# A decoder layer: gates of the first four groups made by token and transposed on TensorE, with the first and fifth turn in another order

## What was changed

For groups 0 to 3 the forget and input gates are projected token by row. ScalarE reads the sums from PSUM and applies each token's scale (made by GpSimd in `gate_scales`) within the tanh and the silu; the gate product is made by token on VectorE; TensorE then transposes both results with eight 128x128 transposes each, and the forget step and the scans read the transposed results from PSUM. `rescale_f` and `rescale_i` remain for groups 4 to 7. The 16 subtractions that make the low parts of the expert matrices go six, five, five over turns 1 to 3 (six, six, four before), three of each five ahead of the gates. Weight sums go to TensorE earlier, half of `places` runs ahead of the first accumulating DMA, the first slot is transposed into another bank ahead of the first-stage residual, and in turns 4 and 5 several steps are reordered: the slot's transpose and low part later, the last two accumulating DMAs later, the split of the factors later.

```diff
...
+def by_token(g):
+
+    return g <= MERGE
+
+
+def rescaled(g):
+
+    return 2 * (g - MERGE - 1)
+
...
+                def gate_scales(g):
+                    i = g % 2
+                    pool.wait_ge(s.x_mc, g + 1)
+                    after(pool, s.tanh, 2 * (g - 1))
+                    after(pool, s.silu, 2 * (g - 1))
+                    for k, m in enumerate((W_F, W_I)):
+                        if g == 0:
+                            pool.wait_ge(s.wscale, 2 * m + 2)
+                        pool.tensor_scalar(x_gate[:, i, k, :], x_mc[:, i, :], w_deq[:, m:m + 1], None, ALU.mult
+                                           ).then_inc(s.x_gate, 1)
...
                 power_x(0)
                 power_x(1)
                 fill_events()
+                number_slots()
                 weight_ready(W_F)
-                number_slots()
                 open_slots()
                 weight_ready(W_I)
+                gate_scales(0)
                 weight_ready(W_G)
+                places(late=False)
                 add_factor(1)
-                places()
+                places(late=True)
+                gate_scales(1)
                 scale_g(0)
                 power_x(2)
...
+                        power_1(p - 1)
                         add_factor(3)
-                        power_1(p - 1)
...
+                    if by_token(g + 1):
+                        gate_scales(g + 1)
                     number_rows(p)
 
...
-                add_factor(6)
...
+                    token_of_row(n)
                     if turn == MERGE + 1:
-                        add_factor(7)
-                    token_of_row(n)
+                        add_factor(6)
...
                     scatter_rows(p)
+                    if turn == MERGE + 1:
+                        add_factor(7)
...
                 def max_row(g):
-                    act.wait_ge(s.mcb, g + 1)
-                    after(act, s.di, 2 * (g - 1))
-                    a.activation(mc_row[:, g % 2, :], bank_c[:, 0:GW], ACT.Copy).then_inc(s.mce, 1)
+                    act.wait_ge(s.mcb, g - MERGE)
+                    after(act, s.di, rescaled(g - 1))
+                    a.activation(mc_row[:, g % 2, :], (bank_z if g == MERGE + 1 else bank_c)[:, 0:GW], ACT.Copy
+                                 ).then_inc(s.mce, 1)
+
+                def tanh_by_token(g, j):
+                    act.wait_ge(s.zf, GT * g + j + 1)
+                    act.wait_ge(s.x_gate, 2 * g + 1)
+                    after(act, s.tt, 2 * g)
+                    after(act, s.ii, GT * (g - 1) + j + 1)
+                    a.activation(flat(t_ch[:, j, :, :]), (bank_a, bank_b)[j][:], ACT.Tanh,
+                                 scale=x_gate[:, g % 2, 0, j:j + 1]).then_inc(s.tanh, 1)
+
+                def silu_by_token(g, j):
+                    act.wait_ge(s.zi, GT * g + j + 1)
+                    act.wait_ge(s.x_gate, 2 * g + 2)
+                    after(act, s.it, 2 * g)
+                    a.activation(flat(i_ch[:, j, :, :]), (bank_c, bank_tr)[j][:], ACT.Silu,
+                                 scale=x_gate[:, g % 2, 1, j:j + 1]).then_inc(s.silu, 1)
+
+                def forget_by_token(g, c):
+                    act.wait_ge(s.tt, 2 * g + c + 1)
+                    after(act, s.scan, 4 * (g - 1) + 2 * c + 2)
+                    a.activation(flat(f_ch[:, c, :, :]), (bank_a, bank_b)[c][:], ACT.Copy, bias=0.5, scale=0.5
+                                 ).then_inc(s.fe, 1)
...
                 def high_h(n):
                     high(n, bank_tr, h_hi, s.th, s.y, s.thh)
@@ -640,22 +692,20 @@
                     square_x(g, 1)
                 weight_sum(W_F)
                 x_by_channel(0)
-                max_row(0)
                 weight_sum(W_I)
                 weight_ready(W_F)
                 weight_sum(W_G)
                 weight_ready(W_I)
-                tanh_f(0, 0)
-                tanh_f(0, 1)
+                tanh_by_token(0, 0)
+                tanh_by_token(0, 1)
                 weight_sum(W_O)
+                silu_by_token(0, 0)
+                silu_by_token(0, 1)
                 weight_ready(W_G)
-                forget(0, 0)
-                silu_i(0, 0)
-                silu_i(0, 1)
-                forget(0, 1)
+                forget_by_token(0, 0)
+                forget_by_token(0, 1)
                 square_g(0, 0)
                 square_g(0, 1)
-                max_row(1)
                 x_by_channel(1)
                 silu_h(0, 0)
                 square_x(2, 0)
@@ -667,19 +717,20 @@
                     g, p = turn, turn - 1
                     if p >= 1:
                         square_1(p - 1)
-                    tanh_f(g, 0)
-                    tanh_f(g, 1)
+                    tanh_by_token(g, 0)
+                    tanh_by_token(g, 1)
                     square_o(p, 0)
                     square_o(p, 1)
+                    silu_by_token(g, 0)
+                    silu_by_token(g, 1)
+                    forget_by_token(g, 0)
+                    forget_by_token(g, 1)
                     if p >= 1:
                         norm_1(p - 1)
-                    forget(g, 0)
-                    silu_i(g, 0)
-                    silu_i(g, 1)
-                    forget(g, 1)
                     square_g(g, 0)
                     square_g(g, 1)
-                    max_row(g + 1)
+                    if not by_token(g + 1):
+                        max_row(g + 1)
...
+                high_a(0)
                 square_1(MERGE - 1)
-                high_a(0)
                 norm_1(MERGE - 1)
 
                 for turn in range(MERGE + 1, N_GROUPS + 1):
                     g, p, n = turn, turn - 1, 2 * turn - LEAD
                     silu_z(n - 1)
-                    if turn == MERGE + 2:
...
-                    high_a(n)
+                    if turn > MERGE + 1:
+                        high_a(n)
                     square_2(n - 1)
...
+                    if turn == MERGE + 2:
+                        high_of_factors()
                     norm_2(n - 1)
                     if is_group(g):
                         silu_h(g, 0)
                     if n >= 2:
                         high_m(n - 2)
+                    if turn == MERGE + 1:
+                        high_a(n)
                     if is_group(g):
                         silu_h(g, 1)
                     if n >= 3:
                         square_3(n - 3)
+                    if turn == MERGE + 1:
+                        o_by_channel(p)
                     silu_z(n)
-                    o_by_channel(p)
+                    if turn > MERGE + 1:
+                        o_by_channel(p)
...
+                def gate_by_token(g, j):
+                    dve.wait_ge(s.tanh, GT * g + j + 1)
+                    dve.wait_ge(s.silu, GT * g + j + 1)
+                    i = flat(i_ch[:, j, :, :])
+                    v.scalar_tensor_tensor(i, flat(t_ch[:, j, :, :]), 1.0, i, ALU.subtract, ALU.mult).then_inc(s.ii, 1)
...
                 def scans(g, c):
                     dve.wait_ge(s.fe, 2 * g + c + 1)
-                    dve.wait_ge(s.ii, 2 * g + c + 1)
+                    if by_token(g):
+                        dve.wait_ge(s.it, 2 * g + c + 1)
+                        gated = (bank_c, bank_tr)[c][:].rearrange("p (a n) -> p a n", a=PC)
+                    else:
+                        dve.wait_ge(s.ii, 2 * g + c + 1)
+                        gated = i_ch[:, c, :, :]
...
-                        v.tensor_tensor_scan(h_ch[:, c, i, :], f_ch[:, c, i, :], i_ch[:, c, i, :],
+                        v.tensor_tensor_scan(h_ch[:, c, i, :], f_ch[:, c, i, :], gated[:, i, :],
...
+                quantise_x(1)
+                order_slots()
                 weight_scale(W_F)
                 round_weights(W_F)
-                order_slots()
                 weight_scale(W_I)
                 round_weights(W_I)
-                rescale_f(0, 0)
-                quantise_x(1)
-                rescale_f(0, 1)
                 weight_scale(W_G)
                 round_weights(W_G)
-                rescale_i(0, 0)
-                rescale_i(0, 1)
                 weigh_eps()
                 find_slots()
                 next_fills()
-                gate_i(0, 0)
+                gate_by_token(0, 0)
+                gate_by_token(0, 1)
+                weight_scale(W_O)
                 scans(0, 0)
-                gate_i(0, 1)
                 scans(0, 1)
...
-                    rescale_f(g, 0)
-                    rescale_f(g, 1)
                     output(p, 0)
                     output(p, 1)
-                    if turn == 1:
-                        weight_scale(W_O)
-                    rescale_i(g, 0)
-                    rescale_i(g, 1)
                     max_o(p, 0)
                     max_o(p, 1)
                     scale_x(g + 1)
                     quantise_x(g + 1)
                     if turn == 1:
+                        slot_offsets()
```

(180 more changed lines are left out.)

7 lines of the change are left out of this document (4 added, 3 removed).

## What the kernel has to compute

```python
# x: (4, 512, 512); ctx: (4, 512, 512), one matrix for each of 4 experts
i = bitlinear(x, Wi); f = sigmoid(bitlinear(x, Wf))      # activations to 8 bits by token, weights to -1, 0, 1
i = silu(i) * (1 - f)
h = scan over the tokens of a sequence: h = f * h + i      # per channel
g = bitlinear(x, Wg)
o = rmsnorm(g) * g_norm_weight * silu(h)
x = layernorm(x + bitlinear(o, Wo))
# each token goes to the expert of its id (4 experts); gate and up use the same matrix
u = x @ ctx[e].T;  x = layernorm(x + (silu(u) * u) @ ctx[e])
x = layernorm(x + (x @ sum_of_8_factors) / sqrt(8) + bias)
```

## Baseline

| | |
|---|---|
| median of 3 runs | 372.76 us (372.07 to 373.64) |
| the profiled execution | 375.51 us, its span 373.7 us |
| PE (TensorE) busy | 290.4 us, 78% |
| DVE (VectorE) busy | 225.5 us, 60% |
| ACT (ScalarE) busy | 230.4 us, 62% |
| POOL (GpSimd) busy | 199.6 us, 53% |
| mean granted clock of TensorE | 0.903 |

### One profiled run, no edit

One profiled execution on the slowest core, in us unless ns is written; L12 is line 12 of the kernel. 1 busy time (PEld: TensorE's weight loads), 2 busy tenths in 40 slices (PEclk: granted clock), 3 DMA queues, 4 the chain that ended last, 5 costly groups with the idle time before them and its releaser, 6 DMA issues.

```text
span 373.7 us, 5740 instructions
## 1 busy us (share of the span) xinstructions
PE 290.4 (78%) x1518; PEld 217.8 (58%) x1518; DVE 225.5 (60%) x488; ACT 230.4 (62%) x456; POOL 199.6 (53%) x381
## 2 busy tenths in 40 slices
PE   1277376664688997997999895998399999999960
PEld 1155134431575775675877674776288888888640
DVE  4699999999188588737756754442234444444320
ACT  4789868785368685766767666356135555555531
POOL 2455867858526456465655847536044444444442
PEclk9998759695599998999999999899689999999985
DMA  7999969733883330012002102101301111100000
GB/s 240 388 387 375 226 122 172 155 95 90 220 168 47 70 113 2 29 50 93 0 30 92 52 28 85 58 28 58 112 28 57 58 47 44 54 30 24 29 7 0
DMA packets 17406, 37.02 MB, mean 99 GB/s; under 512 B 1503, under 2 KB 1631, under 8 KB 17376
## 3 DMA queue, kind: packets, MB, share of 16 engines
q0 software_dynamic: 6496, 15.74, 17.8%
q1 hardware_dynamic: 10880, 20.92, 16.7%
HBM read 26.68 MB, written 10.76 MB: 100 GB/s over the span
## 4 chain that ended last, share of the span: by engine, by line
PE 36%; DMA 7%; POOL 6%; issue 5%; ACT 3%; DVE 3%; POOLq 0%; SPq 0%; DVEq 0%; ACTq 0%
DMA sorted_rows<-r,place 4%; PE bank_m L1264 4%; PE bank_m L1265 4%; PE bank_m L1268 4%; PE bank_z L1264 3%; PE bank_z L1265 3%; PE bank_z L1268 3%; DMA rows<-sorted_rows 3%; PE bank_y L1264 2%; PE bank_y L1265 2%; PE bank_y L1268 2%; PE bank_tr L1235 2%; POOL n_d L313 2%; PE bank_q L1235 2%; POOL x L353 1%
## 5 line engine op out<-in xcount | busy, mean ns | idle before, releaser
L312 POOL TENSOR_SCALAR n_v<-n_dev 128x1 f32<-128x1 f32 (+1 forms) x46 | 10.1, 220 | 62.6 <-ACT x L626 29.9
L1264 PE MATMUL bank_m<-f_hi,m_hi 128*128 128x512 f32 x76 | 32.9, 433 | 3.2 <-DVE f_lo L876 2.4
L1264 PE MATMUL bank_y<-c_hi,h_hi 128*128 x76 | 32.5, 428 | 3.4 <-issue 1.6
L895 DVE TENSOR_TENSOR act_z<-bank_z,act_z 128x512 f32<-128x512 f32 x19 | 13.1, 691 | 35.4 <-ACT act_z L608 35.4
L1264 PE MATMUL bank_z<-c_hi,a_hi 128*128 x76 | 32.9, 433 | 1.6 <-ACT a_hi L594 1.6
L358 POOL DMA_INDIRECT out<-r,token_of x19 | 20.6, 1087 | 23.5 <-ACT r L633 20.2
L1265 PE MATMUL bank_z<-c_lo,a_hi 128*128 x76 | 32.0, 421 | 0.0
L1265 PE MATMUL bank_m<-f_lo,m_hi 128*128 128x512 f32 x76 | 31.7, 417 | 0.0
L1265 PE MATMUL bank_y<-c_lo,h_hi 128*128 x76 | 30.8, 406 | 0.0
L353 POOL TENSOR_TENSOR x<-x,bias_b 128x512 f32<-128x512 f32 x19 | 24.7, 1300 | 11.4 <-PE bank_q L1235 11.2
L313 POOL TENSOR_TENSOR n_d<-n_v,minus_half 128x1 f32<-128x1 f32 (+1 forms) x46 | 28.3, 615 | 3.8
(11 more groups left out here) (205 smaller groups left out, 859.0 us busy)
## 6 DMA issues: line engine op xcount, KB each, us to landing
f_sum<-in_factors POOLq DMA_DIRECT2D x7, 1024.0 KB, 9.6
rows<-sorted_rows SPq DMA_DIRECT2D x19, 256.5 KB, 2.9
xs<-in_x SPq DMA_DIRECT2D x8, 512.0 KB, 6.1
c_stage<-in_ctx_t SPq DMA_DIRECT2D x4, 1024.0 KB, 14.3
sorted_rows<-pad_row SPq DMA_DIRECT2D x1, 1539.0 KB, 21.1
w_stage<-in_wf_t SPq DMA_DIRECT2D x1, 1024.0 KB, 9.0
w_stage<-in_wi_t SPq DMA_DIRECT2D x1, 1024.0 KB, 11.2
w_stage<-in_wg_t SPq DMA_DIRECT2D x1, 1024.0 KB, 13.3
```

The source lines that it names most:

```text
L895: v.tensor_tensor(act_z[:], bank_z[:], act_z[:], ALU.mult).then_inc(s.hid, 1)
L1264: t.matmul(bank[:], hi[:, c, :], w_hi(c), start=(c == 0), stop=False)
```

## A guess before measuring

VectorE was taken to set the pace of turns 1 to 3, TensorE the time from there on. From 372.8 us, 4.7 us off turn 5's start and 2.7 us added at the first mix gave 370.8 us, range 366 to 374.5.

## Timing with the edit

Change in run time: +3.4%.

The changed kernel took 385.64 us (median of 10 runs, 383.98 to 389.18) against 373.73 us for the kernel before (10 runs beside it); the ratio is 1.0335, with a 95% interval of 1.0294 to 1.0376. By the ratio it is slower by 12.5 us (the medians differ by 11.9). Ratios leave out the executions in a slower state that some fall into, so they differ a little from the ratio of the medians; a ratio is turned into us with 373.73 us throughout. The profiled execution's span went from 373.7 to 384.6 us, and the mean granted clock of TensorE from 0.903 to 0.909.

What follows compares the result with a forecast made beforehand.

Steps and rivals of the forecast that it cites:

- the gain of 4 to 5 us at the start of turn 5: TensorE's start of turn 5 was to come 4 to 5 us sooner, as only part of VectorE's 7 us reaches TensorE.
- the sum: The forecast's total: 372.8 us, less 4.7 us at turn 5's start, plus 2.7 us for the later first mix, giving 370.8.
- VectorE sets the pace of turns 1 to 3: Before the slots start, VectorE was to lose about 7 us of work, with four 0.60 us rescales gone from each turn.
- turn 1 together with turn 0, put at 2.4 us: Turns 0 and 1 were to gain about 2.4 us together, since GpSimd's scales arrive only that much earlier.
- without a gap between the starts of turns 2 and 3: VectorE was said to work without a gap for 18.8 us between the starts of turns 2 and 3.
- The split of the factors behind the scans costs 2.7 us: In turn 5, the first mix was to start 16.8 us into the turn instead of 14.1, 2.7 us later.
- The strongest way to slower, 374 us: Last factor's DMA, behind turn 4's scatter, lands late and holds the first mix about 3 us longer; slower overall: chance 0.23.

## Review

### Why the prediction was wrong

The prediction was 370.8 us, a gain of 2 us on the 372.8 us of the first three runs, with 366 to 374.5 as its range. The kernel took 385.6 us against 373.7 us before, 12.5 us more by the ratio. **The main cause is the reorder of turns 4 and 5 and not the gates by token: with the reorder put back and the gates by token kept, the kernel took 371.98 us, 0.9937 of the one before.** Two steps failed: the gain of 4 to 5 us at the start of turn 5, which came out as a loss of 4.5 us, and the cost of the moved DMAs, which had no term in the sum. The parts, put back one after the other:

| put back | ratio to before | worth |
|---|---|---|
| nothing | 1.0335 | |
| the DMAs of factors 6 and 7 at their old places | 1.0138 | 7.4 us |
| and the split of the factors | 1.0031 | 4.0 us |
| and the order of turn 4 (with the first norm's) | 0.9937 | 3.5 us |

The second row rests on four executions and is known to some 5 us either way (1.0012 to 1.0263), so the sum of the first two parts, 11.4 us, is firmer than either. The parts also depend on what else is put back: the order of turn 4, put back by itself, was worth 5.7 us (ratio 1.0183), put back last 3.5.

1. *VectorE sets the pace of turns 1 to 3, and the change takes about 7 us off its work there.* Right that it sets the pace, wrong in size. The residual at the end of turn 3 came 3.3 us sooner and not 7: those of turns 1, 2 and 3 went from 55.69, 74.48, 92.34 to 55.22, 72.00, 89.06 us, so turn 1 together with turn 0, put at 2.4 us, gave 0.5. With less to do, VectorE waited for what it used to cover: 1.91, 0.27 and 0.69 us for TensorE's transposes at the starts of turns 1 to 3, and 1.18, 0.87 and 0.27 us for GpSimd's scales of the output. It was also not quite without a gap between the starts of turns 2 and 3, as the prediction has it: at 63.97 us it had waited 0.27 us for ScalarE. An engine that hardly ever waits doesn't show how much slack the others have; here they lay right behind it.

2. *4 to 5 us of that reach the start of turn 5.* This step failed. Turn 5 started 4.5 us later (134.18 against 129.66 us), and even with the whole reorder put back only 0.3 us sooner (129.37). First, the lead of VectorE didn't reach slot 0. Its rows were issued 1.8 us sooner (87.91 against 89.67 us), but took 7.3 us from issue to use (95.26), and 5.9 before, while the 1 MB DMA of factor 5, issued at 86.16 us, was in flight. In the kernel with the reorder put back the load took 6.5 us, and with that DMA all but left out as well 2.6 us. The Trainium skill, "Trainium Kernel Development and Optimization", section "Key Constraints", says that DMAs issued from the SyncE and GpSimd queues run on the same 16 DMA engines and interleave; the trace agrees, with 6.5 against 2.6 us for one load of 256.5 KB. Second, the prediction had no term for the moved steps of turn 4. The changed order made TensorE wait 1.72, 2.49 and 1.50 us where the old order waited 1.51, 1.56 and 0.71 us, and the first product of slot 1 (twelve matmuls from 118.17 to 123.45 us) took 5.3 us at a granted clock of 0.50, against 2.9 us at 1.00. With DMAs and split at their old places, putting back the order of turn 4 and the squares of the first norm was worth 3.5 us (1.0031 to 0.9937), the squares by themselves nothing (1.0031 and 1.0035).

3. *The split of the factors behind the scans costs 2.7 us, with the first mix 16.8 us into turn 5.* Right in mechanism, a little too small. With the two DMAs at their old places, so that the rows of slot 3 don't hold up the turn, the first mix started 17.5 us into turn 5, and with the split put back as well 14.1 us: 3.4 us. It also took 5.3 us at a granted clock of 0.50 in the one, behind a wait of 5.58 us, and 2.9 us at 1.00 in the other, behind one of 2.04 us. By the ratios the split was worth 4.0 us, with overlapping intervals, so some of these 5.8 us came back later (from the start of turn 5 to the end of the span the two traces differ by 2.9 us). In the changed kernel TensorE waited 4.35 us for the low parts and the first mix took 5.0 us (156.37 to 161.40), in a stretch at 0.54, where it had taken 4.5 us in a stretch at 0.63 before. The Trainium skill, "TensorE: Matmul & The Clock Gate", section "Part 1: The HAM clock gate", says that the array's clock is gated to half when the engine has been idle and released by activity; the trace agrees, with 0.50 from 147.20 us on, after the wait of 5.27 us for the rows of slot 3.

4. *The strongest way to slower, 374 us, was the last factor's DMA behind the scatter of turn 4.* This was the largest single cost, and it stood outside the sum, at about 3 us. The prediction had the DMA landing late for the first mix. It landed in time (ScalarE split the factors at 153.15 us without a wait); what it did was to slow the load of slot 3's rows from 2.8 to 7.1 us. TensorE waited 5.27 us for them, where the kernel before waited 0.30 us. With the DMAs of factors 6 and 7 put back this wait was 1.11 us and the time fell by 7.4 us by the ratios, 4.9 us by the two profiled spans. The traces account for 4.8 us: 4.2 us of wait, and 1.8 us of clock behind it (from the transpose of slot 3 to the next transpose of x TensorE needed 4.0 us, 147.20 to 151.19 us, starting at a granted clock of 0.50, and 2.2 us, 142.03 to 144.25 us, with the DMAs put back), less 1.2 us by which the wait for the low parts of the factors grew. What the ratios show beyond that lies within their interval.

The sum was therefore wrong in its sign: three delays on TensorE's path add up to 14.9 us, in the order of the table, and the gates by token, with the new order of turns 0 to 3, gave back 2.4 us (0.7 to 4.0). The delays sit at waits that the old kernel showed at 0.3 to 2.4 us, in a stage from which most of what TensorE loses reaches the end: the first mix started 12.6 us later, the span ended 10.9 us later.

### What to carry to other kernels

- A moved step is a change of its own. When a change both removes work and moves steps, cost every moved step by the wait that it feeds on the engine that sets the time; here the removal was off that path and the moves were on it.
- Put a large background transfer where no small one is awaited. The 1 MB transfer of factor 7 met no awaited load when it was issued at about 116 us, 19 us or more ahead of the next one, and cost 4.9 to 7.4 us when it was issued 3 us ahead of a load that TensorE needed. The same holds the other way for factor 6, which the change moved away from the loads of slots 1 and 2: TensorE waited for the rows of slot 1 for 1.51 us in the kernel before and 2.74 us in the one with the whole reorder put back, and not at all in the changed kernel. Factor 6 late, all else as before, was not measured.
- A stall of a few microseconds on the matmul engine can cost more than itself, since the work behind it can start at half clock: read the granted clock of the stretch behind every wait.

### What the runs showed of the hardware that was not expected

- A load of 256.5 KB landed 2.6 to 3.4 us after its issue with no accumulating DMA of 1 MB in flight, and 5.8 to 9.3 us after it with one issued 1 to 5 us ahead. That holds for the loads of slots 0 to 4 in all eight traces of this case, forty loads.
- The clock can fall after the work has come back. After waits of 1.72 and 2.49 us with 0.62 us of transposes between them, the next product of the changed kernel began at a granted clock of 0.50; from 112.06 us to its start at 118.17 us TensorE had run transposes alone, 1.9 us of them. In a kernel with nearly the same waits (1.73 and 2.50 us) its first matmuls started 0.23 to 0.33 us apart and the later ones 0.43 us apart, so that the level fell some 0.8 us into the product. Waits of 2.04 and 2.37 us ahead of the first mix, in two other kernels, left it at 1.00; in the kernel before, a wait of 2.44 us was followed by 0.63.
